# h stored and loaded by eight channels, composites loaded once and copied on chip, x loaded by whole strips

## Chip, cores and metric

One Trainium2 chip, 8 cores; each core runs the same program on one image of a batch of eight. The metric is the device time of the slowest core in microseconds. The cores of one die (0 to 3, 4 to 7) share their granted TensorE clock closely. Before the change: 1369.69 us, the median of three runs (1366.28 to 1381.23).

## What is computed

Per image, x is [64, 256, 256], float32; C = 256 hidden channels:

```python
x = conv(x, w_in) + b_in                    # 1x1, 64 -> 256 channels
xp = patches(x, 8, 8)                       # 8x8 patches
xp = irfft2(rfft2(xp) * fft_filter)         # one filter per channel
x = conv(unpatch(xp), w_dw, groups=256)     # 7x7 depthwise, 'SAME'
x = gelu(x + b_dw)
y = conv(x, w_out) + b_out                  # 1x1, 256 -> 64 channels
```

The filter on a patch is a circular convolution of 8x8, and the depthwise convolution follows it, so the kernel joins both into one matrix per channel, the "composite", from the pixels of a block to the pixels around it.

## The kernel before

Every float32 operand is split into a high part and a rest, and a product is three matmuls of such parts. The program has three stages.

**Stage 1, `conv_in_beside_composites`.** The image is cut into 16 strips of 16 rows, a strip into blocks of 16x8 pixels (128 pixels, the partitions of what follows). `load(u)` brings a strip of x in two DMAs, its left half to partitions 0 to 63 of `xs`, its right half to 64 to 127 (L178), in runs of 128 pixels. `split_strip` (L279) gives ACT (L323) and DVE (L354) the parts for `xsplit`: the high part stays in the own half of the partitions, the rest goes to the other half. PE multiplies by w_in (L238, L239; both halves of the partitions hold w_in), `put_pair` (L304, copies at L313) evicts to `h_first` for even strips and `h_last` for odd ones, and `store` (L182) writes a strip's h to DRAM in eight pieces, in runs of four channels x 32 blocks = 512 bytes. An eviction into `h_first` or `h_last` waits until the stores of the strip that was there have landed. The last strip stays in `h_last` in SBUF. In between PE, ACT and DVE build the composites (L258 to L275) and SP stores them by groups of four channels. All DMAs are on SP's queue, in an order written out in `steps`.

**Stage 2, `composites_applied_then_conv_out`, first part.** 256 channels in 64 groups of four. For each group k SP loads h (`load_h`, L516: 128 partitions x 15 strips x 4 channels x 32 blocks, two slots) and the composites (`load_e`, L510: three DMAs of 64 partitions, since lower and upper partitions need the same rows at different offsets, rows 0 to 13 below, 8 to 21 above, and rows 8 to 13 once more below at 16 to 21; three slots of `eraw`). POOL copies the 16th strip of h from `h_last` (`put_last`, L711). ACT converts the composites (`composite_hi`, L659), DVE subtracts for the rest (`composite_lo`, L736), POOL does so for the lowest rows (`elo_under`, L725). Per channel DVE makes `hi` (L768), `lo` (L776), `beside` (L777) and `low` (L781), and ACT the upper halves of `low` and `beside` (L651); these four tiles have three slots each. PE does 18 matmuls of 224 to 306 columns (L616), and ACT the gelu (L682) into `g`. `store_g` puts 16 pixels of each block into `direct` in SBUF and the others into DRAM.

SP's order for group k is: load h of k+2 (waits until DVE has finished with group k), load composites of k+4 (wait until DVE and POOL have finished with k+1), then store g of k, which waits for ACT's gelu of each channel. POOL's order: the last strip's h of k+1 (waits for DVE's L776 of the group before), then the subtractions of group k.

**Stage 3** loads the gelu'd channels and multiplies by w_out (L631), with bias on ACT and DVE (L702, L795).

## Time and profile before

| | |
|---|---|
| median of three runs | 1369.69 us |
| the profiled execution's own time | 1363.37 us |
| its span, core 7 (slowest) | 1361.6 us |
| PE / PE weight load busy | 90% / 80% |
| DVE / ACT / POOL busy | 79% / 73% / 8% |
| DMA moved | 338 MB, 248 GB/s on average |
| chain that ended last | DMA 29%, DVE 26%, PE 7% |

The page shows one execution on its slowest core. Busy shares are averages over three stages with different limits, so they name no bound by themselves; what is worth knowing is which wait ends last in each stage. A matmul's duration includes its way through a pipeline, so neighbours overlap and a busy PE is not PE at its peak. DVE's and ACT's operations are shown from start to end; one may start some tens of ns before its forerunner has ended.

### The profile page before, as it was taken

The numbers are of one execution on the slowest core, as the hardware profiler recorded it, in microseconds if no ns is written. First come the engines' busy times: TensorE is split into PE (matmuls) and PEld (weight loads), VectorE is DVE, ScalarE is ACT, GpSimd is POOL, SyncE is SP. The second block draws the span as 40 slices with busy tenths as digits, with TensorE's granted clock in tenths as the row PEclk, the third lists the DMA queues.
The fourth block names the chain that finished last, engine by engine and source line by source line (L and its number), as shares of the span: only waits on it lengthen the run. The fifth ranks groups of instructions, "written<-read, shape, count | busy, mean of one in ns | idle before, by whom it ended". The sixth has DMA issues, their size and how long they took to land.

```text
span 1361.6 us, 23444 instructions; the slowest of 8 cores (1343.5 to 1361.6 us)
## 1 busy us (share of the span) xinstructions
PE 1219.4 (90%) x8464; PEld 1089.8 (80%) x8464; DVE 1076.9 (79%) x1672; ACT 989.0 (73%) x1390; POOL 111.6 (8%) x197
## 2 busy tenths in 40 slices
PE   2999999999965999999989999989999978887776
PEld 2999999999965989898989999989999944433332
DVE  4657666676756989888989998988998969998887
ACT  2546555555635888878978887878888868887775
POOL 0000000000001111111112111111111100000000
PEclk9878887778876888788878887878887878998999
DMA  8499999899976988898989988889898679999994
GB/s 181 94 277 263 245 272 286 208 288 257 265 214 163 262 230 248 235 229 241 262 231 254 259 244 236 262 231 239 242 265 242 186 239 340 328 330 324 325 314 124
DMA packets 257240, 338.07 MB, mean 248 GB/s; under 512 B 14860, under 2 KB 199782, under 8 KB 250086
## 3 DMA queue, kind: packets, MB, share of 16 engines
q1 hardware_dynamic: 257126, 336.57, 88.6%
q8 instruction: 69, 1.13, 0.4%
q14 instruction: 45, 0.37, 0.1%
HBM read 174.77 MB, written 153.09 MB: 241 GB/s over the span
## 4 chain that ended last, share of the span: by engine, by line
DMA 29%; DVE 26%; PE 7%; issue 4%; ACT 3%; SPq 1%; ACTq 0%
DMA sp_h<-hidden 24%; DVE sp_lo L776 7%; DVE sp_hi L768 5%; DMA y<-h_last 5%; PE out_ps L616 4%; PE out_ps L631 3%; DVE sp_beside L777 3%; DVE sp_elo L736 3%; DVE h_last L795 3%; DVE out_graw L792 3%; DVE sp_low L781 3%; ACT out_ghi L699 2%; DMA sp_eraw<-composites 1%; DVE out_direct L792 1%; SPq L510 0%
## 5 line engine op out<-in xcount | busy, mean ns | idle before, releaser
L616 PE MATMUL out_ps<-sp_hi,sp_ehi 128*128 128x272 f32 (+1 forms) x1024 | 322.1, 315 | 48.9 <-DVE sp_low L781 48.9
L616 PE MATMUL out_ps<-sp_hi,sp_elo 128*128 128x272 f32 (+1 forms) x1024 | 316.9, 309 | 0.0
L616 PE MATMUL out_ps<-sp_lo,sp_ehi 128*128 128x272 f32 (+1 forms) x1024 | 316.6, 309 | 0.0
L616 PEld LDWEIGHTS out_ps<-sp_hi,sp_ehi 128*128 128x128 f32 x1024 | 224.7, 219 | 60.8 <-DVE sp_low L781 31.0
L651 ACT CAST sp_low<-sp_hi 64x512 fp32r<-64x512 f32 x256 | 164.5, 643 | 91.5 <-DVE sp_hi L768 85.8
L616 PE MATMUL out_ps<-sp_low,sp_ehi 128*48 128x238 f32 (+3 forms) x1024 | 227.6, 308 | 0.0
L616 PEld LDWEIGHTS out_ps<-sp_lo,sp_ehi 128*128 128x128 f32 x1024 | 227.1, 222 | 0.0
L616 PEld LDWEIGHTS out_ps<-sp_hi,sp_elo 128*128 128x128 f32 x1024 | 224.4, 219 | 0.0
L631 PE MATMUL out_ps<-out_ghi,out_w_parts 128*64 128x512 f32 x512 | 173.5, 422 | 50.6 <-DVE out_graw L792 41.6
L776 DVE SCALAR_TENSOR_TENSOR sp_lo<-sp_h,sp_b_in,sp_hi 128x512 fp32r<-128x512 f32 x256 | 192.2, 751 | 4.6
L682 ACT ACTIVATE sp_g<-out_ps,sp_b_dw 128x561 f32<-128x561 f32 x256 | 186.1, 727 | 8.9 <-PE out_ps L616 5.1
L768 DVE TENSOR_SCALAR sp_hi<-sp_h,sp_b_in 128x512 fp32r<-128x512 f32 x256 | 130.0, 508 | 68.0 <-DMA sp_h<-hidden 55.1
L238 PE MATMUL in_psx<-in_w_hi,in_xsplit 128*128 128x256 f32 x512 | 155.8, 330 | 22.5 <-DVE in_xsplit L354 15.5
L631 PEld LDWEIGHTS out_ps<-out_ghi,out_w_parts 128*64 128x64 f32 x512 | 65.2, 143 | 131.1 <-DVE out_graw L792 84.2
L651 ACT CAST sp_beside<-sp_hi 64x512 fp32r<-64x512 f32 x256 | 163.4, 638 | 0.0
L616 PE MATMUL out_ps<-sp_beside,sp_elo_under 128*48 128x238 f32 (+1 forms) x512 | 159.6, 312 | 0.0
L792 DVE TENSOR_TENSOR out_graw<-out_graw,out_ghi 128x1024 fp32r<-128x1024 f32 x112 | 136.3, 1227 | 23.6 <-ACT out_ghi L699 22.2
L239 PE MATMUL in_psx<-in_w_lo,in_xsplit 128*128 128x256 f32 x512 | 145.9, 310 | 0.0
L616 PEld LDWEIGHTS out_ps<-sp_low,sp_ehi 128*48 128x48 f32 x1024 | 139.0, 137 | 0.2
L238 PEld LDWEIGHTS in_psx<-in_w_hi,in_xsplit 128*128 128x128 f32 x512 | 115.5, 226 | 25.0 <-issue 17.9
L702 ACT ACTIVATE h_last<-out_ps,out_bias 64x512 f32<-64x512 f32 x64 | 82.3, 1286 | 51.4 <-PE out_ps L631 38.3
L239 PEld LDWEIGHTS in_psx<-in_w_lo,in_xsplit 128*128 128x128 f32 x512 | 116.1, 227 | 0.0
(68 smaller groups left out, 2037.3 us busy)
## 6 DMA issues: line engine op xcount, KB each, us to landing
sp_h<-hidden SPq DMA_DIRECT2D x64, 960.0 KB, 11.6
out_graw<-gelu SPq DMA_DIRECT2D x54, 1056.0 KB, 14.0
gelu<-sp_g SPq DMA_DIRECT2D x64, 726.0 KB
hidden<-in_h_first SPq DMA_DIRECT2D x64, 512.0 KB, 5.0
hidden<-h_last SPq DMA_DIRECT2D x56, 512.0 KB, 6.7
sp_eraw<-composites SPq DMA_DIRECT2D x128, 196.0 KB, 7.1
in_xs<-x SPq DMA_DIRECT2D x32, 512.0 KB, 8.5
y<-h_last SPq DMA_DIRECT2D x16, 1024.0 KB, 12.9
```

Of the source, the lines that this page charges most:

```text
L238: pe.matmul(out, lhs, real(whi[:, :]), start=True, stop=False)
L239: mm = pe.matmul(out, lhs, real(wlo[:, :]), start=False, stop=True)
L616: mm = pe.matmul(bank[0:reached, r0 + dy - t0:r1 + dy - t0, 0:cols], real(e.rearrange("p y x -> p (y x)")), real(v[:, c % V_SLOTS, r0:r1, ...
L631: mm = pe.matmul(y_ps[0:D, q % NB].rearrange("p (t c) -> p t c", c=BX), real(w_parts[:, f, a]), real(v[:, f]), start=i == 0, stop=i == len ...
L651: done = act.copy(real(t[64:128, c % V_SLOTS, :, PAD:PAD + BX]), src)
L682: act.activation(g[:, k % 2, j], ps[:, c % BUFS, AT:AT + TY * TROW].rearrange("p (t c) -> p t c", c=TROW)[:, :, 0:TX], ACT.Gelu, bias=b_dw ...
L702: act.activation(dst, src, ACT.Identity, bias=bias[:, 0:1]).then_inc(y_out[0], 1)
L736: dve.tensor_tensor(real(elo[:, k % E_SLOTS, :, dx, :, 0:cols]), comp, ehi[:, k % E_SLOTS, :, dx, 0:BLK_Y, 0:cols], ALU.subtract).then_inc ...
L768: dve.tensor_scalar(real(big), src, in_bias, None, ALU.add).then_inc(h_hi, 1)
L776: dve.scalar_tensor_tensor(real(rest), src, in_bias, big, ALU.add, ALU.subtract).then_inc(h_lo, 1)
L777: dve.tensor_copy(real(beside[0:64, slot, :, 2 * PAD:2 * PAD + BX]), hi[64:128, slot, :, inside]).then_inc(lower_dve, 1)
L792: dve.tensor_tensor(real(window(q)), window(q), ghi[:, q % HI_SLOTS], ALU.subtract).then_inc(g_lo, 1)
```

## The change

- DRAM's `hidden` is laid out by groups of eight channels (`HGRP`): h is stored in runs of 1024 bytes and loaded by 32 DMAs of 1920 KB. For channels 0 to 127 there are three slots, two of them lent from the upper half of `direct`, which is not written before channel 128; after that there are two, `h_own` and the part of `h_last` whose channels POOL has already copied. The first group comes in two DMAs of four channels.
- The composites of a group are loaded once, to partitions 64 to 127; POOL copies them to partitions 0 to 63 in two instructions, for group k+3 behind its subtractions of group k.
- A strip of x is loaded by one DMA of 64 partitions with 16 KB each, even strips to partitions 0 to 63, odd ones to 64 to 127; `split_strip` follows.

```diff
@@ -35,6 +35,7 @@
 GRP = 4
+HGRP = 8
 BANK = 512
@@ -138,7 +139,8 @@
         whi, wlo = n_.sbuf("w_hi", [128, C]), n_.sbuf("w_lo", [128, C])
-        xs = n_.sbuf("xs", [128, 2, BLK_Y, HW])
+        xs = n_.sbuf("xs", [128, BLK_Y, W])
         xsplit = n_.sbuf("xsplit", [128, 2, HALVES, SETS, PX])
@@ -175,16 +177,15 @@
                 wait(sp, x_lo, CUTS * (u - 1))
-                for f in range(HALVES):
-                    sp.dma_start(xs[64 * f:64 * f + D, u % 2],
-                                 x[:, u * BLK_Y:(u + 1) * BLK_Y, f * HW:(f + 1) * HW]).then_inc(x_loaded[u % 2], DMA)
+                first = u % 2 * 64
+                sp.dma_start(xs[first:first + D], x[:, u * BLK_Y:(u + 1) * BLK_Y, :]).then_inc(x_loaded[u % 2], DMA)
             def store(u, piece):
...
                 c0, c1 = piece * C // PIECES, (piece + 1) * C // PIECES
-                sp.dma_start(h_view[u, :, c0 // GRP:c1 // GRP, :],
-                             hs[u % 2][:, c0:c1, :].rearrange("p (g j) b -> p g (j b)", j=GRP)
+                sp.dma_start(h_view[u, :, c0 // HGRP:c1 // HGRP, :],
+                             hs[u % 2][:, c0:c1, :].rearrange("p (g j) b -> p g (j b)", j=HGRP)
                              ).then_inc(h_stored[u % 2], DMA)
@@ -279,11 +280,12 @@
             rows = slice(BLK_Y // 2 * top, BLK_Y // 2 * (top + 1))
-            eng.wait_ge(x_loaded[u % 2], (u // 2 + 1) * DMA * HALVES)
+            eng.wait_ge(x_loaded[u % 2], (u // 2 + 1) * DMA)
             wait(eng, mm_done, (u - 1) * SETS)
-            own, other = slice(64 * f, 64 * f + 64), slice(64 - 64 * f, 128 - 64 * f)
+            first = u % 2 * 64
+            own, other = slice(first, first + 64), slice(64 - first, 128 - first)
             blocks = xsplit[:, u % 2, f].rearrange("p b (r x) -> p r b x", x=BLK_X)
-            return (xs[own, u % 2, rows].rearrange("p r (b x) -> p r b x", x=BLK_X), blocks[own, rows],
+            return (xs[own, rows, f * HW:(f + 1) * HW].rearrange("p r (b x) -> p r b x", x=BLK_X), blocks[own, rows],
                     blocks[other, rows])
@@ -406,9 +408,12 @@
-    GROUPS, _, STORED, _, BX = h_dram.shape
+    H_GROUPS, _, STORED, _, BX = h_dram.shape
     BY = STORED + 1
     C, D = w_out_t.shape
+    GROUPS = C // GRP
+    HALF = H_GROUPS // 2
+    H_SLOTS = 3
     W = y.shape[2]
@@ -445,6 +450,13 @@
         bias = o.sbuf("bias", [D, 1])
+        mem = ExitStack()
+        lent = Stage(nc, sems, mem, "lent")
+        lent.sbuf("kept", [128, DIRECT, TY - 1, TX])
+        h_lent = lent.sbuf("h", [128, 2, BY, HGRP, BX])
+        mem.close()
         direct = o.sbuf("direct", [128, KH, DIRECT, TY - 1, TX])
@@ -454,7 +466,7 @@
         elo_under = n.sbuf("elo_under", [128, E_SLOTS, GRP, UNDER, BLK_X])
-        h = n.sbuf("h", [128, 2, BY, GRP, BX])
+        h_own = n.sbuf("h", [128, BY, HGRP, BX])
         hi, lo = n.sbuf("hi", [128, V_SLOTS, BY, ROW]), n.sbuf("lo", [128, V_SLOTS, BY, ROW])
@@ -463,14 +475,20 @@
         yb = h_last[0:2 * D].rearrange("p c b -> p (c b)")[:, 0:(TY - 1) * W].rearrange("p (t w) -> p t w", w=W)
+        in_last = h_last[:, 0:C // 2, :].rearrange("p c b -> p (c b)").rearrange("p (y j b) -> p y j b",
+                                                                               j=HGRP, b=BX)
+        h_slots = [(h_own[:], h_lent[:, 0], h_lent[:, 1])[k % H_SLOTS] for k in range(HALF)]
+        h_slots += [(in_last, h_own[:])[k % 2] for k in range(HALF, H_GROUPS)]
         ps = o.psum("ps", [128, BUFS, 2 * BANK])
...
         e_loaded = [n.sem(f"e_loaded{i}") for i in range(E_SLOTS)]
-        h_loaded, h_put = [n.sem(f"h_loaded{i}") for i in range(2)], n.sem("h_put")
+        h_loaded = [n.sem(f"h_loaded{i}") for i in range(H_SLOTS)]
+        h_early, h_put = n.sem("h_early"), n.sem("h_put")
         raw_zero, zero = n.sem("eraw_zero"), n.sem("zero")
...
         lower_dve, lower_act = n.sem("lower_dve"), n.sem("lower_act")
+        e_copied = n.sem("e_copied")
         e_hi, e_lo, e_under = n.sem("e_hi"), n.sem("e_lo"), n.sem("e_under")
@@ -487,6 +505,10 @@
         block = ctx.enter_context(nc.Block())
+        def free_from(k):
+            return HGRP * (k - H_SLOTS + 1 if k < HALF else k - 1)
         def window(q):
@@ -503,18 +525,17 @@
                 row = GRP * SPREAD
-                dst = eraw[:, k % E_SLOTS].rearrange("p r c x -> p (r c x)")
-                for parts, r0, y0 in ((slice(0, 64), 0, 0), (slice(64, 128), PATCH, 0), (slice(0, 64), BLK_Y, PATCH)):
-                    rows = SPREAD - y0
-                    sp.dma_start(dst[parts, r0 * row:(r0 + rows) * row],
-                                 e_dram[k][:, y0 * row:]).then_inc(e_loaded[k % E_SLOTS], DMA)
+                dst = eraw[64:128, k % E_SLOTS].rearrange("p r c x -> p (r c x)")
+                sp.dma_start(dst[:, PATCH * row:(PATCH + SPREAD) * row], e_dram[k]).then_inc(e_loaded[k % E_SLOTS], DMA)
             def load_h(k):
-                wait(sp, h_lo, GRP * (k - 1))
-                sp.dma_start(h[:, k % 2, 0:STORED].rearrange("p y j b -> p (y j b)"),
-                             h_dram[k].rearrange("p y j b -> p (y j b)")).then_inc(h_loaded[k % 2], DMA)
+                if k == HALF:
+                    sp.wait_ge(h_put, HALF)
+                else:
+                    wait(sp, h_lo, free_from(k))
+                sp.dma_start(h_slots[k][:, 0:STORED].rearrange("p y j b -> p (y j b)"),
+                             h_dram[k].rearrange("p y j b -> p (y j b)")).then_inc(h_loaded[k % H_SLOTS], DMA)
             def store_g(k):
@@ -551,7 +572,10 @@
                              ).then_inc(y_stored[r % 2], DMA)
-            load_h(0)
+            for j in range(0, HGRP, GRP):
+                sp.dma_start(h_slots[0][:, 0:STORED, j:j + GRP].rearrange("p y j b -> p y (j b)"),
+                             h_dram[0][:, :, j:j + GRP].rearrange("p y j b -> p y (j b)")
+                             ).then_inc(h_loaded[0] if j else h_early, DMA)
             for t, src in ((b_in, b_in_r), (b_dw, b_dw_r)):
@@ -563,8 +587,12 @@
             for k in range(GROUPS):
-                if k + 2 < GROUPS:
-                    load_h(k + 2)
+                kh, odd = divmod(k, HGRP // GRP)
+                if not odd:
+                    if kh + 2 <= HALF:
+                        load_h(kh + 2)
+                    elif HALF < kh + 1 < H_GROUPS:
+                        load_h(kh + 1)
                 if k + E_SLOTS + 1 < GROUPS:
@@ -653,7 +681,8 @@
             def composite_hi(k, d):
-                act.wait_ge(e_loaded[k % E_SLOTS], 3 * DMA * (k // E_SLOTS + 1))
+                act.wait_ge(e_loaded[k % E_SLOTS], DMA * (k // E_SLOTS + 1))
+                act.wait_ge(e_copied, 2 * (k + 1))
                 wait(act, mm_done, (k - E_SLOTS + 1) * GRP)
@@ -704,19 +733,28 @@
             def put_last(k):
-                wait(pool, h_lo, GRP * (k - 1))
-                wait(pool, e_under, 2 * (k - 1))
-                nc.gpsimd.tensor_copy(h[:, k % 2, STORED], h_last[:, k * GRP:(k + 1) * GRP, :]).then_inc(h_put, 1)
+                wait(pool, h_lo, free_from(k))
+                nc.gpsimd.tensor_copy(h_slots[k][:, STORED], h_last[:, k * HGRP:(k + 1) * HGRP, :]).then_inc(h_put, 1)
+            def copy_composites(k):
+                pool.wait_ge(e_loaded[k % E_SLOTS], DMA * (k // E_SLOTS + 1))
+                for rows, src in ((slice(0, SPREAD), slice(PATCH, ROWS_R)), (slice(BLK_Y, ROWS_R), slice(BLK_Y, ROWS_R))):
+                    nc.gpsimd.tensor_copy(eraw[0:64, k % E_SLOTS, rows], eraw[64:128, k % E_SLOTS, src]
+                                          ).then_inc(e_copied, 1)
             put_last(0)
+            pool.wait_ge(h_put, 1)
+            pool.wait_ge(raw_zero, 2)
+            for k in range(E_SLOTS):
+                copy_composites(k)
+            pool.wait_ge(e_copied, 2 * E_SLOTS)
             pool.wait_ge(zero, 13)
             for k in range(GROUPS):
-                if k + 1 < GROUPS:
-                    put_last(k + 1)
-                pool.wait_ge(h_put, min(k + 2, GROUPS))
+                if k % (HGRP // GRP) == 0 and k // (HGRP // GRP) + 1 < H_GROUPS:
+                    put_last(k // (HGRP // GRP) + 1)
+                    pool.wait_ge(h_put, k // (HGRP // GRP) + 2)
                 pool.wait_ge(e_hi, 2 * (k + 1))
@@ -725,6 +763,10 @@
                                             ).then_inc(e_under, 1)
+                if k + E_SLOTS < GROUPS:
+                    pool.wait_ge(e_under, 2 * (k + 1))
+                    copy_composites(k + E_SLOTS)
+                    pool.wait_ge(e_copied, 2 * (k + E_SLOTS + 1))
         @block.vector
@@ -754,11 +796,16 @@
                 k, j = divmod(c, GRP)
-                if j == 0:
-                    dve.wait_ge(h_loaded[k % 2], DMA * (k // 2 + 1))
-                    dve.wait_ge(h_put, k + 1)
-                src = h[:, k % 2, :, j, :]
+                kh, jh = divmod(c, HGRP)
+                if c == 0:
+                    dve.wait_ge(h_early, DMA)
+                    dve.wait_ge(h_put, 1)
+                elif c == GRP:
+                    dve.wait_ge(h_loaded[0], DMA)
+                elif jh == 0:
+                    dve.wait_ge(h_loaded[kh % H_SLOTS], DMA * (kh // H_SLOTS + 1))
+                    dve.wait_ge(h_put, kh + 1)
+                src = h_slots[kh][:, :, jh, :]
                 inside = slice(PAD, PAD + BX)
@@ -801,7 +848,7 @@
     e_dram = nc.dram_tensor("composites", [C // GRP, PATCH * PATCH, SPREAD * GRP * SPREAD], F32).ap()
-    h_dram = nc.dram_tensor("hidden", [C // GRP, 128, BY - 1, GRP, BX], F32).ap()
+    h_dram = nc.dram_tensor("hidden", [C // HGRP, 128, BY - 1, HGRP, BX], F32).ap()
     g_dram = nc.dram_tensor("gelu", [C, 128, BY * (BX + 1)], F32).ap()
```

## Rows read from the trace of the kernel before

**Rows 1.** All cores: median span and mean granted clock of the two dies.

```profile
die 0 (median of its cores): 1349.3 us, clock 0.961
die 1 (median of its cores): 1359.9 us, clock 0.831
```

**Rows 2.** Windows, core 7: stretch, busy of PE, PEld, DVE, ACT, POOL; clock, DMA, GB/s.

```profile
200.00:400.00 200.00, 193.13 (x1692) 190.39 (x1690) 130.53 (x163) 111.75 (x162) 0.00 (x0) 0.80 0.96 258
...
600.00:800.00 200.00, 193.75 (x1392) 188.76 (x1391) 178.71 (x347) 171.77 (x271) 33.85 (x59) 0.81 0.90 247
...
1120.00:1340.00 220.00, 179.14 (x667) 86.89 (x665) 196.14 (x167) 175.53 (x167) 0.00 (x0) 0.94 0.97 318
```

**Rows 3.** Instructions of L768, 450 to 1090 us, core 7, then core 0, with waits.

```profile
L768 DVE TENSOR_SCALAR sp_hi<-sp_h,sp_b_in x244: 487/489/867, 452.0 to 1086.2; 128x512 fp32r<-128x512 f32 x122
...
  DMA sp_h<-hidden: 55.1, 44
...
L768 DVE TENSOR_SCALAR sp_hi<-sp_h,sp_b_in x237: 486/489/909, 449.8 to 1074.3; 128x512 fp32r<-128x512 f32 x119
...
  DMA sp_h<-hidden: 64.0, 43
```

**Rows 4.** Timeline, core 7: first matmul of two channels, one more in between.

```profile
700.65 0.31 PE L616 MATMUL out_ps<-sp_hi,sp_ehi 128*128 128x272 f32 x1
...
705.58 0.31 PE L616 MATMUL out_ps<-sp_hi,sp_ehi 128*128 128x272 f32 x1
```

**Rows 5.** Timeline of DVE, core 7: start, duration, instruction.

```profile
707.71 0.69 DVE L736 TENSOR_TENSOR sp_elo<-sp_eraw,sp_ehi 128x512 fp32r<-128x512 f32 x1
...
736.96 0.61 DVE L768 TENSOR_SCALAR sp_hi<-sp_h,sp_b_in 128x512 fp32r<-128x512 f32 x1
737.49 1.07 DVE L736 TENSOR_TENSOR sp_elo<-sp_eraw,sp_ehi 128x512 fp32r<-128x512 f32 x1
...
746.80 0.60 DVE L768 TENSOR_SCALAR sp_hi<-sp_h,sp_b_in 128x512 fp32r<-128x512 f32 x1
```

**Rows 6.** Timeline of POOL, core 7.

```profile
407.81 0.29 POOL L711 COPY sp_h<-h_last 128x128 f32<-128x128 f32 x1 [4.17 <-DVE sp_beside L752]
...
736.73 1.27 POOL L725 TENSOR_TENSOR sp_elo_under<-sp_eraw,sp_ehi 64x144 fp32r<-64x144 f32 x2
```

**Rows 7.** Instruction groups of POOL by form: busy us, mean ns, idle before.

```profile
L725 POOL TENSOR_TENSOR sp_elo_under<-sp_eraw,sp_ehi 64x192 fp32r<-64x192 f32 x64 | 40.5, 634 | 4.8
L725 POOL TENSOR_TENSOR sp_elo_under<-sp_eraw,sp_ehi 64x144 fp32r<-64x144 f32 x64 | 35.9, 561 | 15.6 <-ACT sp_ehi L659 10.6
L711 POOL COPY sp_h<-h_last 128x128 f32<-128x128 f32 x64 | 34.4, 537 | 941.2 <-DVE sp_lo L776 534.9 <-POOLq L131 402.1 <-DVE sp_beside L752 4.2
L347 POOL MEMSET h_last<- 128x512 f32 x1 | 0.5, 524 | 0.3 <-POOLq L860 0.3
...
L860 POOL MEMSET const-float32-1.0<- 128x1 f32 x1 | 0.1, 100 | 0.0
```

**Rows 8.** DMA issues: count, KB each, median us from issue to landing.

```profile
sp_h<-hidden SPq DMA_DIRECT2D x64, 960.0 KB, 11.6
...
sp_eraw<-composites SPq DMA_DIRECT2D x128, 196.0 KB, 7.1
in_xs<-x SPq DMA_DIRECT2D x32, 512.0 KB, 8.5
...
sp_eraw<-composites SPq DMA_DIRECT2D x64, 84.0 KB, 10.2
```

**Rows 9.** Waits, core 7, whole span: us in total, times, longest.

```profile
PEld in_psx L238 <- ACT in_h_first L313: 7.1, 6, 2.7
...
PE in_psx L238 <- DVE in_h_first L313: 6.4, 6, 2.5
```

**Rows 10.** Window between the two stages, core 7, columns as in group 2.

```profile
403.00:424.00 21.00, 0.00 (x0) 0.00 (x0) 7.33 (x22) 3.87 (x6) 1.99 (x4) 0.50 0.82 202
```

**Rows 11.** Instructions of L777, 450 to 1090 us, core 7: ns min/median/max.

```profile
L777 DVE CAST sp_beside<-sp_hi x245: 422/423/428, 449.7 to 1087.5; 64x512 fp32r<-64x512 f32 x123
```

## Prediction

> **What bounds the kernel now.** I read the view of the cores first. The upper die (cores 4 to 7) runs at a mean granted clock of 0.831 and sets the time; the lower one has 0.961 and is only 10.6 us shorter [rows 1]. A seventh of clock buys one per cent of time, so TensorE is not what most of the kernel waits for. All sums below are made for core 7, whose span of 1361.6 us stands in an execution of 1363.37 us; the median of the three runs, 1369.69, is 6.3 us above it, and the forecast is carried over by adding the same difference.
>
> The windows by stage come next [rows 2]. In the first stage (to about 400 us) PE is busy 193.1 of 200 us on core 7 and the DMA engines 96% at 258 GB/s. In the second (composites applied, about 420 to 1090 us) PE is busy 193.8 of 200, DVE 178.7, and DMA 89% at 247 GB/s. In the last stage the same engines move 318 GB/s at 97%: the large runs there cost less time per byte. The change does not touch that stage.
>
> Then the second stage by channel. DVE's first instruction of a channel, L768, stands 244 times from 452.0 to 1086.2 us on core 7: 2.610 us a channel, 10.44 us for a group of four. In this stretch DVE waited 55.1 us for h (44 times), which is 0.90 us a group. Core 0 has 237 of them from 449.8 to 1074.3, that is 10.58 us a group, with 64.0 us of waits [rows 3]. So DVE, which waits for little but the h transfer, sets the pace on both dies. PE is just below: two channels begin 4.93 us apart when nothing stalls it (clock 0.81), 9.86 us a group [rows 4].
>
> **POOL and DVE.** A group in which DVE did not wait, from the L768 at 736.96 to that at 746.80, took 9.84 us; POOL's work of a group fell on top of it (its two subtractions are the 1.27 us at 736.73 [rows 6]). The subtraction L736 beside POOL took 1.07 us there; where POOL had finished, 0.69 [rows 5]. POOL's copy of 128 elements took 0.29 us while DVE was idle, at 407.81, and 0.54 on average in the stage [rows 6, 7]. So each of the two holds the other up. This is the price of the change.
>
> The Trainium skill (SBUF — State Buffer, "Who interferes with whom") says the same as a rule against the change: GpSimd and VectorE share a port pair, an operation holds it to its end and the other blocks. By that rule a POOL copy costs DVE the whole time that it moves data; the trace agrees in the 0.38 us that L736 loses.
>
> **The change, part by part.**
>
> *h in groups of eight, three slots.* 64 transfers of 960 KB become 32 of 1920 KB (the first one cut in two), and for the first 128 channels a third slot lets each start a whole group of eight before it is wanted. Today a transfer starts when its slot is released and lands 11.6 us later [rows 8], against the 9.84 us in which DVE uses up the other slot; that is the 0.90 us wait. With over 20 us of lead it goes: 0. For the last 128 channels there are two slots. The load is issued behind the stores of the group before, which SP's queue reaches when ACT's gelu is done: say 5 us into a 21 us group (one PE channel of 2.46 us, a gelu, the issues). 16 us are left for 1920 KB. At 11.6 us for the first 960 KB and 3 to 4 us more for the rest (960 KB at the 247 to 318 GB/s of [rows 2]), it lands after about 15: just in time. I take 0, and keep up to 3 us a load (15 loads, 45 us) for the range.
>
> *Composites once, copied by POOL.* The loads go from 196+196+84 KB a group [rows 8] to 196 KB, 280 KB less of about 2.6 MB (247 GB/s for 10.44 us), and SP issues one DMA for three. POOL gets two copies over 64 partitions, of 784 and 336 elements. The rate of a POOL operation: 512 elements of memset take 0.524 us and one takes 0.100, so 0.83 ns an element; the two-input subtractions of 144 and 192 elements differ by 73 ns for 48, 1.52 ns [rows 7]. A copy with one input is nearer to the memset: its 0.29 us for 128 elements leaves 0.18 fixed at 0.83. So the 1120 elements keep DVE out for up to 0.93 us. DVE also has gaps between its operations, and a copy begins in one: for two copies I take off 0.11 us each, which leaves 0.71. Bounds: 0 if it all fell beside DVE's work, 1.70 at 1.52 ns. The last row of h, put by POOL, is as many elements as before: 0.
>
> The Trainium skill (GPSIMD Engine Reference, "Elementwise — side-by-side cycle accounting") counts about 1.03 cycles an element for the simplest bodies and 2.6 for two inputs. By its 1.03 cycles at 1.2 GHz the copies would hold the port 0.96 us, an estimate that agrees with my choice.
>
> Sum: 9.84 + 0.71 = 10.55 us a group, 0.11 above today's 10.44. Over 63 groups **+7 us** on core 7; on core 0 (10.58) -2 us. The wait is removed and about as much is paid to POOL.
>
> *Order on SP and POOL.* POOL no longer waits for L776 of the group before, so the composites' under part comes earlier. But now load e(k+4) waits for POOL's subtraction of k+1, which queues behind the copy of k+3, which waits for load e(k+3). That loop is one transfer (7.1 us [rows 8]) plus about 3.5 us of POOL, near 10.6 us, against a period of 10.55; when h's 1920 KB go first it is longer, when they don't it is shorter, and two groups of lead lie between. Behind SP's wait stand the stores of g, behind POOL's wait the composites of PE. I take 0 and keep it as a rival.
>
> *h stored in runs of 1024 bytes instead of 512; x by one DMA per strip.* Same bytes, fewer packets, so DMA time falls in a stage that is at 96%. What can be gained there is what PE loses to it: PE and its weight loads waited 6.4 and 7.1 us for the evictions into h_first, which wait for stores [rows 9]. I take **-4 us**, bounds 0 and -13. x lands 8.5 us after issue [rows 8] and is wanted a strip (24 us) later, so one DMA of 1 MB to 64 partitions is hidden; only the first is on the path, where 1 us either way is allowed. The splits on ACT and DVE keep shape and number.
>
> *Between the stages.* From 403 to 424 us PE does nothing; DMA moves 202 GB/s [rows 10]. Two things change. Ahead of the third group's composites stand now 2 x 1.92 MB of h, 0.26 MB of biases and 3 x 0.20 MB of composites, 4.7 MB, which at 202 to 250 GB/s land 19 to 23 us after 403. And POOL copies all three groups before its first subtraction, without which PE can't begin: with DVE idle a copy pair is 0.84 + 0.46 = 1.3 us and the two subtractions 1.2. PE begins at 425 to 429 instead of 424; on DVE's side the second group's composites, wanted in channel 0, are as late. With two conversions and the first channel behind them I take **+5 us** (2 to 9).
>
> Together -4 + 5 + 7 = +8 us: 1371 in the terms of the profiled execution, **1378 us** in those of the median. (A change under 1% can't be told from none here.)
>
> **Rivals.**
>
> A. *POOL's copies cost DVE little.* They are large, and if they fit beside DVE's single-port phases, the group falls to the 9.86 us of PE: -0.58 x 63 = -37 us; with -4 + 5 the time is 1334. For it: the cast L777 was never longer than 0.428 us, whatever POOL did [rows 11]. Against it: L736. With a loss of 0.3 us the group is 10.14 and the time 1352. Chance 0.22, for all with a loss below some 0.35.
>
> B. *Copies at the two-input rate.* 9.84 + 1.70 = 11.54: +69 us, 1440. For it: the only POOL operations over 64 partitions in the trace are at that rate. This is the full form of the lock rule of the skill's page named above. With a rate halfway (1.2 us) it is 1408. Chance 0.16.
>
> C. *The composites or the second half's h come late.* One mechanism: everything is on one queue, and a transfer of 1920 KB stands ahead of 196 KB of composites; if that lands later than some 16 us after issue, PE or DVE stall 1 to 3 us every second group. 32 x 1 = +32 us: about 1410. For it: 960 KB already take 11.6. Against: 11% fewer bytes. Chance 0.16.
>
> D. *The transfer is no lighter* and h's wait stays (0.9 us a group on top of the copies): +57 us. With three slots nothing speaks for it in the first half. Chance 0.04.
>
> My forecast, a period between 10.3 and 10.7 us and a time of 1356 to 1390, has 0.42. The range of 1345 to 1420 leaves out A's lower part and B's upper. Faster by over 1% (below 1356): A, 0.22. Slower (above 1383): B, C and D with 0.36 less what of them is small, 0.02, and the upper 0.03 of mine: 0.37. Within 1%: 0.41.
>
> **What would show it.** DVE's wait for h (55.1 us) should be near 0 in the first 128 channels; L736, L781, L768 and L776 should each be longer on average, by 0.71 us a group together; two POOL copies of about 0.85 to 1.1 and 0.5 to 0.7 us a group should appear. If DVE's busy time in the stage is unchanged, A is right. If POOL's 784-element copy takes over 1.4 us, B. If PE waits for L725 or ACT for the copied composites, C. In the first stage the wait for the h stores should shrink, and PE's first matmul of the second stage come some 5 us later relative to the stage's start. What would make the forecast wrong most likely is the size of the loss per POOL element: 0.1 us a group is 6 us.

## The result and the profile after

The changed kernel took 1467.1 us (median of four runs), the kernel before 1367.99 us beside it: ratio 1.073, interval 1.065 to 1.081. That is some 89 us above the forecast of 1378 and outside its range. The first rows are the changed kernel's busy times on its slowest core, core 5.

```profile
span 1468.6 us, 23368 instructions; the slowest of 8 cores (1442.2 to 1468.6 us)
## 1 busy us (share of the span) xinstructions
PE 1187.8 (81%) x8464; PEld 1049.7 (71%) x8464; DVE 1127.5 (77%) x1672; ACT 989.8 (67%) x1390; POOL 210.6 (14%) x293
```

DVE has 50.6 us more work than before (1076.9), but the time grew by twice that, and its share of the span fell from 79% to 77%. So DVE's own work is not the bound. The windows (columns as in [rows 2]) show every engine idle more than before in the second stage:

```profile
379.00:407.00 28.00, 0.00 (x0) 0.00 (x0) 7.05 (x21) 3.87 (x6) 5.90 (x9) 0.50 0.69 171
600.00:800.00 200.00, 166.01 (x1146) 160.20 (x1147) 156.26 (x280) 139.44 (x219) 51.90 (x74) 0.90 0.63 170
```

Against [rows 2], PE is busy 166 of 200 us in place of 194, DVE 156 in place of 179, and the DMA engines 63% in place of 90%. Nothing is full. From PE's first to last matmul of the stage it is 757 to 788 us on the eight cores (664 to 675 before): 11.8 to 12.3 us a group against 10.4 to 10.5. The pause of PE ahead of the stage is 32 to 38 us, before 24 to 28. The first and the last stage hardly differ. What idle engines wait for is in the view of the waits (total us, times, longest), then that of SP's queue, whose L52 is the helper through which it waits for POOL ahead of a composites' load:

```profile
POOL sp_eraw L743 <- DMA sp_eraw<-composites: 570.4, 63, 17.1
PEld out_ps L644 <- issue: 146.6, 26, 35.1
PE out_ps L644 <- POOL sp_elo_under L763: 115.6, 25, 7.7
DVE sp_hi L815 <- PE out_ps L644: 77.6, 43, 7.4
```

```profile
SPq L52 <- POOL sp_elo_under L763: 413.7, 60, 16.3
```

POOL waits for the composites, SP waits for POOL before it loads the next composites, and PE waits for POOL. The chain that ended last gives the composites' DMA 29% of the span, the largest single item (before, it was h's load with 24%):

```profile
DMA sp_eraw<-composites 29%; PE out_ps L644 7%; DMA y<-h_last 4%; POOL sp_elo_under L763 4%; PE out_ps L659 3%; DVE h_last L842 3%; DVE out_graw L839 3%; POOL sp_eraw L743 2%; DVE sp_lo L823 2%; DVE sp_hi L815 2%; ACT out_ghi L728 1%; DVE sp_beside L824 1%; DMA h_last<-hidden 1%; DVE sp_elo L778 1%; DVE sp_low L828 1%
```

The loop can be followed step by step in the timelines of SP's queue and of POOL (start, duration; in brackets idle time before it):

```profile
605.73 0.91 SPq L537 DMA_DIRECT2D lent_h<-hidden  x1
610.34 0.48 SPq L529 DMA_DIRECT2D sp_eraw<-composites  x1
610.86 4.44 SPq L545 DMA_DIRECT2D out_direct<-sp_g  x4
615.35 1.08 SPq L550 DMA_DIRECT2D gelu<-sp_g  x2
628.06 0.49 SPq L529 DMA_DIRECT2D sp_eraw<-composites  x1
```

```profile
607.45 1.44 POOL L743 COPY sp_eraw<-sp_eraw 64x784 f32<-64x784 f32 x2 [5.92 <-DMA sp_eraw<-composites]
608.97 1.29 POOL L763 TENSOR_TENSOR sp_elo_under<-sp_eraw,sp_ehi 64x144 fp32r<-64x144 f32 x2
624.20 1.97 POOL L743 COPY sp_eraw<-sp_eraw 64x784 f32<-64x784 f32 x2 [13.94 <-DMA sp_eraw<-composites]
626.23 0.47 POOL L737 COPY lent_h<-h_last 128x256 f32<-128x256 f32 x1
626.79 1.20 POOL L763 TENSOR_TENSOR sp_elo_under<-sp_eraw,sp_ehi 64x144 fp32r<-64x144 f32 x2
634.32 1.45 POOL L743 COPY sp_eraw<-sp_eraw 64x784 f32<-64x784 f32 x2 [6.34 <-DMA sp_eraw<-composites]
635.85 1.81 POOL L763 TENSOR_TENSOR sp_elo_under<-sp_eraw,sp_ehi 64x144 fp32r<-64x144 f32 x2
```

SP issues the composites at 610.34, behind an h load of 1920 KB (605.73). POOL gets them at 624.20, 13.86 us later. It copies, puts the last row of h, subtracts, and is done at 627.99; at 628.06 SP may issue the next composites. No h load stands ahead of these, and they are there at 634.32, 6.26 us later. SP has nothing in its way from 616.43 on (615.35 + 1.08): it stands 11.6 us at the wait. The copies at 607.45 and 634.32 are two groups apart: 26.9 us, where two groups took 20.9 before.

This pair of turns is longer than most. Two issues behind an h load that are 24 pairs apart give the mean:

```profile
433.26 2.12 SPq L529 DMA_DIRECT2D sp_eraw<-composites  x1
1038.76 0.48 SPq L529 DMA_DIRECT2D sp_eraw<-composites  x1
```

605.5 us for 24 pairs are 25.2 us a pair. Over the same stretch POOL begins its copy on average 12.6 us after an issue behind an h load and 5.8 us after one of the others, and from there to the end of its subtractions it needs 3.8 and 3.2 us. These four legs add up to 25.4 us: the loop alone gives the period.

The terms of the forecast that can be read here, by form (busy us, mean ns of one, idle before):

```profile
L743 POOL COPY sp_eraw<-sp_eraw 64x784 f32<-64x784 f32 x64 | 65.7, 1027 | 570.4 <-DMA sp_eraw<-composites 570.4
L743 POOL COPY sp_eraw<-sp_eraw 64x336 f32<-64x336 f32 x64 | 45.5, 710 | 0.0
L824 DVE CAST sp_beside<-sp_hi 64x512 fp32r<-64x512 f32 x256 | 130.8, 511 | 8.0
L828 DVE CAST sp_low<-sp_lo 64x512 fp32r<-64x512 f32 x256 | 123.3, 482 | 0.0
```

The copies take 1.03 and 0.71 us; the forecast was 0.85 to 1.1 and 0.5 to 0.7. DVE's 50.6 us more over 64 groups are 0.79 us a group, forecast 0.71. The cast that was never longer than 0.428 us [rows 11] is now 0.511 us on average.

### The profile page after: what moved, and what is told of

The parts are those of the page before. It is cut to its first block, busy times and chain, and to the rows that moved or that the text cites. A ratio compares the mean times of both kernels' runs of the same rounds, so it can differ in the third digit from the quotient of the medians.

```text
span 1468.6 us, 23368 instructions; the slowest of 8 cores (1442.2 to 1468.6 us)
## 1 busy us (share of the span) xinstructions
PE 1187.8 (81%) x8464; PEld 1049.7 (71%) x8464; DVE 1127.5 (77%) x1672; ACT 989.8 (67%) x1390; POOL 210.6 (14%) x293
## 4 chain that ended last, share of the span: by engine, by line
DMA 35%; DVE 13%; PE 10%; POOL 7%; issue 7%; ACT 2%; SPq 1%; POOLq 0%; ACTq 0%
DMA sp_eraw<-composites 29%; PE out_ps L644 7%; DMA y<-h_last 4%; POOL sp_elo_under L763 4%; PE out_ps L659 3%; DVE h_last L842 3%; DVE out_graw L839 3%; POOL sp_eraw L743 2%; DVE sp_lo L823 2%; DVE sp_hi L815 2%; ACT out_ghi L728 1%; DVE sp_beside L824 1%; DMA h_last<-hidden 1%; DVE sp_elo L778 1%; DVE sp_low L828 1%
## 5 line engine op out<-in xcount | busy, mean ns | idle before, releaser
L644 PEld LDWEIGHTS out_ps<-sp_hi,sp_ehi 128*128 128x128 f32 x1024 | 213.2, 208 | 179.3 <-issue 146.6
L659 PE MATMUL out_ps<-out_ghi,out_w_parts 128*64 128x512 f32 x512 | 169.4, 413 | 61.0 <-DVE out_graw L839 50.0
L644 PEld LDWEIGHTS out_ps<-sp_hi,sp_elo 128*128 128x128 f32 x1024 | 213.9, 209 | 0.0
L644 PEld LDWEIGHTS out_ps<-sp_lo,sp_ehi 128*128 128x128 f32 x1024 | 212.8, 208 | 0.0
L743 POOL COPY sp_eraw<-sp_eraw 64x784 f32<-64x784 f32 (+1 forms) x128 | 107.6, 869 | 570.4 <-DMA sp_eraw<-composites 570.4
L239 PE MATMUL in_psx<-in_w_hi,in_xsplit 128*128 128x256 f32 x512 | 141.6, 305 | 33.1 <-DVE in_xsplit L356 14.4
L824 DVE CAST sp_beside<-sp_hi 64x512 fp32r<-64x512 f32 x256 | 130.8, 511 | 8.0
L240 PE MATMUL in_psx<-in_w_lo,in_xsplit 128*128 128x256 f32 x512 | 132.5, 288 | 0.0
L239 PEld LDWEIGHTS in_psx<-in_w_hi,in_xsplit 128*128 128x128 f32 x512 | 100.7, 197 | 37.0 <-issue 22.3
L828 DVE CAST sp_low<-sp_lo 64x512 fp32r<-64x512 f32 x256 | 123.3, 482 | 0.0
```

The source lines that it names most:

```text
L239: pe.matmul(out, lhs, real(whi[:, :]), start=True, stop=False)
L240: mm = pe.matmul(out, lhs, real(wlo[:, :]), start=False, stop=True)
L644: mm = pe.matmul(bank[0:reached, r0 + dy - t0:r1 + dy - t0, 0:cols], real(e.rearrange("p y x -> p (y x)")), real(v[:, c % V_SLOTS, r0:r1, ...
L659: mm = pe.matmul(y_ps[0:D, q % NB].rearrange("p (t c) -> p t c", c=BX), real(w_parts[:, f, a]), real(v[:, f]), start=i == 0, stop=i == len ...
L743: nc.gpsimd.tensor_copy(eraw[0:64, k % E_SLOTS, rows], eraw[64:128, k % E_SLOTS, src]).then_inc(e_copied, 1)
L824: dve.tensor_copy(real(beside[0:64, slot, :, 2 * PAD:2 * PAD + BX]), hi[64:128, slot, :, inside]).then_inc(lower_dve, 1)
```

## Experiments

Theory: the closed loop of composites' load, POOL copy, POOL subtraction and SP's wait costs most of the 99 us. Rivals: the copies hold DVE up; h by eight channels costs by itself (late loads, a longer start); the x strips cost in the first stage. Ratios are to the kernel before, run beside each.

**1. The loop opened: POOL subtracts for group k+1 ahead of the copy for k+3.**

```diff
+            subtract(0)
             for k in range(GROUPS):
                 ...                      # put_last as before
-                (subtractions of group k)
+                if k + 1 < GROUPS:
+                    subtract(k + 1)
                 if k + E_SLOTS < GROUPS:
                     copy_composites(k + E_SLOTS)
```

> The changed kernel with one thing moved on POOL: the subtractions of group k+1 come before the copies of group k+3, so that the load of composites k+4 no longer waits behind the landing of the load of k+3. Same work, same DMAs. Loop theory (load, copy, subtraction, next load is a closed chain that takes 12.46 us a group): the chain opens, the period falls to about 10.6 to 10.9 us, what DVE needs beside POOL, and the time to 1355 to 1380 us; POOL's time waiting for composites may stay, PE's waits for POOL's subtraction vanish. Port theory (the loss is DVE held up by POOL's copies): the copies are all there, so the time stays above 1440 us.

Measured 1399.67 us, ratio 1.022 (1.019 to 1.025): 67 us less for an order of instructions, but 20 us above the range expected for the loop alone. DVE's busy time is as high as ever (1131.9 us), so the copies' hold on DVE is not the 67 us. No wait of PE for POOL's subtraction is left among the large ones, and SP's wait for POOL fell from 413.7 to

```profile
SPq L52 <- POOL sp_elo_under L751: 17.3, 4, 15.8
```

The loop is shown. The 30 us that stay above the kernel before have another cause.

**2. The composites in three loads as before, no copies; h by eight and x by strips kept.**

```diff
-                dst = eraw[64:128, k % E_SLOTS]...
-                sp.dma_start(dst[:, ...], e_dram[k])...
+                for parts, r0, y0 in ((slice(0, 64), 0, 0), (slice(64, 128), PATCH, 0), (slice(0, 64), BLK_Y, PATCH)):
+                    sp.dma_start(...)
-            copy_composites(...)
+                    wait(pool, e_under, 2 * k)     # POOL's own subtractions, ahead of put_last
```

> The changed kernel with the composites as before: three loads a group, no copies on POOL; h by eight channels and x by whole strips stay. Both theories: the loss is gone. Loop theory and port theory together: period at PE's and DVE's own pace, 9.9 to 10.3 us, time 1335 to 1355 us, with DVE's waits for h only in the second half of the channels. If the time stays above 1400 us, h by eight or x by strips carries the loss instead, through the 1920 KB transfers.

Measured 1390.75 us, ratio 1.016 (1.010 to 1.021), 36 to 56 us above what was expected. Without any copy the kernel is still slower than before, so h by eight costs by itself (the x strips are the other candidate; experiment 8 clears them). The waits name where (this kernel's DVE):

```profile
DVE sp_hi L805 <- DMA h_last<-hidden: 29.5, 7, 6.4
DVE sp_hi L805 <- DMA sp_h<-hidden: 28.4, 8, 5.0
```

All fifteen are in the second half, where h has two slots. By the starts of POOL's subtractions on this core a group takes 10.4 us from group 0 to 32 and 11.2 from there to the last; in experiment 1 it is 10.3 and 11.7. The timelines around one such load (SP's queue, POOL, DVE; POOL's put of the last row waits for the same release of the slot as the load):

```profile
1024.07 0.90 SPq L541 DMA_DIRECT2D sp_h<-hidden  x1
```

```profile
1013.76 0.59 POOL L740 COPY sp_h<-h_last 128x256 f32<-128x256 f32 x1 [14.47 <-DVE sp_lo L813]
```

```profile
1039.66 0.49 DVE L805 TENSOR_SCALAR sp_hi<-sp_h,sp_b_in 128x512 fp32r<-128x512 f32 x1 [3.38 <-DMA sp_h<-hidden]
```

The slot was free at 1013.76, the load was issued at 1024.07, 10.3 us later, behind a composites' load and the stores of a whole group, and DVE had its data at 1039.66. The forecast had said 5 us.

**3. The composites' load ahead of h's on SP's queue, loop kept.**

```diff
+                if k + E_SLOTS + 1 < GROUPS:
+                    load_e(k + E_SLOTS + 1)
                 kh, odd = divmod(k, HGRP // GRP)
                 (load_h as in the changed kernel)
-                if k + E_SLOTS + 1 < GROUPS:
-                    load_e(k + E_SLOTS + 1)
```

> The changed kernel with SP's order turned in even groups: the load of composites k+4 is issued before the load of h, not behind it. The loop stays closed, but no 1920 KB stand ahead of 196 KB. If what matters is that transfer ahead (landing 14 to 18 us after, against 6.3 us in the other groups), each turn of the loop takes about 6.3 + 3.7 = 10 us and the time falls to 1375 to 1400 us. If the loop is slow for another reason, or the port sets the pace, the time stays above 1440 us. h is issued later, so DVE's waits for h in the second half may grow over the 47 us that they are now.

Measured 1400.4 us, ratio 1.023 (1.019 to 1.026), the upper end of what was expected and as good as opening the loop. The loop is still there (SP waits 249.2 us for POOL) but turns faster. A pair of turns (SP's queue, then POOL):

```profile
642.85 0.49 SPq L529 DMA_DIRECT2D sp_eraw<-composites  x1
643.39 0.57 SPq L537 DMA_DIRECT2D sp_h<-hidden  x1
650.71 0.49 SPq L529 DMA_DIRECT2D sp_eraw<-composites  x1
```

```profile
646.80 1.67 POOL L743 COPY sp_eraw<-sp_eraw 64x784 f32<-64x784 f32 x2 [4.02 <-DMA sp_eraw<-composites]
660.51 1.68 POOL L743 COPY sp_eraw<-sp_eraw 64x784 f32<-64x784 f32 x2 [9.87 <-DMA sp_eraw<-composites]
```

The composites ahead of h are there after 3.95 us. The next ones are issued 7.3 us behind h and still take 9.8 us. From 424 to 750 us a pair takes 21.7 us (legs 4.3 + 3.8 + 10.2 + 3.2), against 25.2 in the changed kernel. So the 1920 KB still delay every second load, but the load lands 2.4 us sooner than right behind them, and the first half is still paced by the loop. In the second half DVE waits for h again (42.1 us).

**4. The kernel before with the copies alone (one load of composites, h by four).**

```diff
-                for parts, r0, y0 in (...three...):
-                    sp.dma_start(...)
+                sp.dma_start(dst[:, PATCH * row:(PATCH + SPREAD) * row], e_dram[k])...
+                    copy_composites(k + E_SLOTS)      # behind POOL's subtraction of k
```

> The kernel before with one part of the change alone: composites loaded once and copied by POOL; h in groups of four and x in halves as before. Loop theory: every turn has 960 KB of h ahead of its 196 KB, and in this order POOL's subtraction also waits for DVE's group; a turn is 8 to 10 us of transfer and 3.7 us of POOL, so the period is 12 to 13.5 us and the time 1460 to 1550 us. Port theory alone: 0.8 us a group on DVE's path, 1400 to 1425 us. If composites once were harmless without h by eight, it would be 1370 us or less.

Measured 1429.4 us, ratio 1.043 (1.040 to 1.046): between the two forecasts, 31 us below that of the loop and 4 us above that of the copies' hold on DVE. The waits decide for the loop: SP waits 347.7 us for POOL, and from 460 to 1000 us the legs (7.8 us of transfer, 3.8 of POOL) add up to 11.6 us, against a period of 11.3 to 11.6 us a group over the stage. The transfer was forecast at 8 to 10 us. So copies and loop together cost 60 us behind 960 KB of h; no run opens the loop in this kernel to part them. PE waits for POOL here too:

```profile
PE out_ps L613 <- POOL sp_elo_under L736: 80.9, 40, 4.8
```

**5 and 6. In the second half, h's load one group of four earlier, ahead of the odd group's stores,** on the kernel of experiment 1 (with copies) and on that of 2 (three loads).

```diff
                 if not odd:
                     if kh + 2 <= HALF:
                         load_h(kh + 2)
-                    elif HALF < kh + 1 < H_GROUPS:
-                        load_h(kh + 1)
+                elif HALF < kh + 2 < H_GROUPS:
+                    load_h(kh + 2)
```

> The version with POOL's subtraction ahead of its copy (1399.7 us), and in the second half, where h has two slots, each load of h is issued one group of four channels earlier: ahead of the stores of the odd group instead of behind them. In that version the first 32 groups took about 10.4 us each and the last 32 about 11.7; in the second half the load was issued 10 to 11 us after its slot was free. Theory (what is left of the loss is mostly this late issue): the second half comes down to about 10.5 us a group, 32 x 1.2 = 38 us less at most, so 1362 to 1375 us, and DVE's waits for h of the second half fall from about 50 us to under 10. Rival (the second half is slow because POOL's copies and gelu's stores crowd it): less than 10 us gained, 1390 to 1400.

> The same move of h's load on the version that loads the composites in three pieces as before (1390.75 us, no copies on POOL). Theory: its last 32 groups go from 11.3 to 11.7 us to about 10.4, so 1355 to 1365 us; and the difference to the kernel with copies that gets the same move prices the copies against the two loads that they save: with 0.79 us more of DVE busy a group it is up to 50 us if DVE sets the pace, near 0 to 10 us if the copies fall in DVE's slack. Rival (h by eight costs through the traffic itself): stays above 1380.

Measured 1356.3 us (ratio 0.994, 0.990 to 0.997) and 1344.92 us (0.984, 0.977 to 0.991): 43 and 46 us less than without the move (by the ratios 2.8 and 3.2%, 39 and 43 us). Both gained more than expected, and both are a little faster than the kernel before, by 0.6% and 1.6%. DVE's waits for h are gone in both. The window from 600 to 800 us, with copies and then with three loads:

```profile
600.00:800.00 200.00, 188.02 (x1367) 172.73 (x1366) 193.88 (x342) 169.25 (x267) 62.19 (x86) 1.00 0.73 212
```

```profile
600.00:800.00 200.00, 190.46 (x1425) 184.56 (x1424) 185.56 (x355) 176.01 (x277) 29.51 (x47) 0.97 0.86 244
```

With copies DVE is busy 193.9 of 200 us: it is the bound (experiment 11 tests this), and all eight cores take the same 669 us for the stage (668.5 to 669.6), 10.45 us a group. With three loads it is 645 to 656 us. Of the 46 us that the copies add to DVE (1132.6 against 1086.5), 13 to 24 us reach the stage's end; the rest falls into time in which DVE is otherwise idle.

**7. In addition to 5, the first three composites ahead of h's second group.**

```diff
-            load_e(0)
+            for k in range(E_SLOTS):
+                load_e(k)
             load_h(1)
-            for k in range(1, E_SLOTS + 1):
-                load_e(k)
+            load_e(E_SLOTS)
```

> The kernel with the subtraction ahead and h's load earlier, and in addition the first three composites are loaded ahead of h's second group of eight (1920 KB). Theory: PE's pause between the first two stages, 32 to 38 us with this change and 25 to 28 us before, comes back to 25 to 29 us: 6 to 9 us less than the same kernel without this edit. Rival (the pause comes from POOL's six copies at the start or from the first h loads): within 2 us of it.

Measured 1353.82 us, ratio 0.992 (0.988 to 0.996); the interval overlaps that of 5. PE's pause is 28 to 32 us (mean of the cores 29.7) against 32 to 39 in 5 (35.5), so the order is worth about 6 us in the traces, the lower end of the 6 to 9 expected; the times (2.5 us) can't tell it from nothing.

**8. The kernel before with the x strips alone** (the edits of `xs`, `load` and `split_strip` from the change).

> The kernel before with the x strips of the change alone (one DMA of 64 partitions with 16 KB each in place of two of 8 KB). The prediction's term is -4 us (0 to -13) out of the first stage's short PE waits. Theory: 1362 to 1370 us, the first stage ends 0 to 5 us earlier and the others don't change. Rival (a strip now loads 64 partitions alone, which the DMA engines fill worse): 1370 to 1380.

Measured 1365.05 us, ratio 0.9985 (0.996 to 1.001): no difference. PE ends the first stage at 381 to 385 us here and at 375 to 378 in 5, where h is also stored in runs of 1024 bytes. The first stages of these two kernels differ in nothing else, so the few us gained there come from h's stores, not from x, as far as one trace of each can tell.

**9. The order of 7 on the kernel of 6.**

> Composites in three loads, as before, h by eight with its load one group earlier in the second half (1344.9 us), and in addition the first three composites ahead of h's second group. Theory: PE's pause between the first two stages falls from 35 to 40 us to the 25 to 28 us of the kernel before, since here POOL copies nothing at the start: 1333 to 1340 us, ratio to the kernel before 0.975 to 0.982. Rival (the pause is set by something else, as 28 to 31 us with copies and this order show): 1340 to 1345.

Measured 1345.42 us, ratio 0.982 (0.978 to 0.985): not told apart from 6, and above the 1333 to 1340 expected. PE's pause is 26 to 35 us (mean 30.7), where 25 to 28 was expected. The two are the best kernels of the study, about 1.7% under the kernel before.

**10. The changed kernel with h's load earlier and the loop kept** (the edit of 5 alone).

> The changed kernel (1467 us) with h's load one group earlier in the second half and nothing else: POOL's subtraction still stands behind its copy, so the loop of POOL, SP and the composites' load is closed. With the loop open the same move gave 43 us (1399.7 to 1356.3). Theory (loop and late h load add up, since a 1920 KB load stands ahead of every second composites' load in both halves): about 30 to 43 us less, 1424 to 1437. Rival (in the second half the two delays hide each other): under 15 us less, 1452 or more.

Measured 1464.38 us, ratio 1.068 (1.063 to 1.073), which overlaps the changed kernel's own interval. The rival holds: the late h load is hidden behind the loop. So the 67 us of experiment 1 are not the whole price of the loop: with h's load earlier, opening it is worth 108 us (1464.38 against 1356.3), and the two faults together cost less than the sum of each alone (111 us against 108 and 43). The loop's waits are all there (core 2):

```profile
POOL sp_eraw L743 <- DMA sp_eraw<-composites: 559.1, 63, 19.6
PE out_ps L644 <- POOL sp_elo_under L763: 88.4, 24, 6.4
```

**11. The kernel of 5 with each of POOL's copies made twice.**

```diff
+                for again in range(2):
+                    if again:
+                        pool.wait_ge(e_copied, 4 * k + 2)
                     for rows, src in (...):
                         nc.gpsimd.tensor_copy(...)
```

> The kernel with the subtraction ahead and h's load earlier (1356.3 us), in which POOL makes each copy of the composites twice. With one copy DVE is busy 46 us more than with three loads (1132.6 against 1086.5 us) and a group takes 10.45 us against 10.15. Theory (DVE sets the pace once it is held up, and there is no slack left): the second copy costs what it adds to DVE, about 45 us, 1390 to 1405. Rival (most of it still falls in slack, as 28 of the first 46 us did): 10 to 25 us, 1366 to 1381.

Measured 1408.64 us, ratio 1.028 (1.024 to 1.033). The stage takes 713 to 714 us on all cores, 44 us more than in 5, and DVE is busy 44 us more (1176.7 against 1132.6): once DVE is the bound, a copy costs the stage one for one what it takes from DVE. The whole time grew by 52 us (3.5% by the ratios, 48 us), slightly past the 1390 to 1405 expected; the rival (10 to 25 us) is out.

## Why the prediction was wrong

The step that failed is "Order on SP and POOL", taken at 0 and kept as a rival. The loop was named rightly, and so were POOL's 3.5 us a turn (3.8 and 3.2 measured). Three things were not:

- *The transfer was mis-sized.* "One transfer (7.1 us)" was the landing time before, where at most 960 KB stood ahead. Measured are 12.6 us behind h's 1920 KB and 5.8 us without, 9.2 on average. The forecast saw the two cases ("longer", "shorter") and let them cancel; they don't, as a pair of groups pays the sum of both. With POOL's legs it is 25.4 us a pair, not 2 x 10.6 (25.2 by the issues; 23.6 to 24.6 as the mean of the whole stage with its first and last groups).
- *"Two groups of lead lie between."* In a closed loop lead is no cover. Each load waits, by way of POOL, for the load before it, so the period is at least the sum of the legs, whatever lies between. The forecast's own 10.6 against 10.55 already said that nothing was to spare.
- *What hangs behind the wait.* SP's wait also holds the stores of g, and the next h load behind them.

Rival C had the right place (PE waiting for L725's successor, one queue, 1920 KB ahead of the composites) but priced it at 32 x 1 us, as a lateness of single transfers that land later than 16 us. They landed after 12.6 us on average and the kernel lost time all the same. As a loop it is 67 us when removed alone and 108 us with h's load earlier (experiments 1 and 10).

A second step, hidden in the changed kernel by the first (experiment 10), was mis-sized: the second half's h load, "say 5 us into a 21 us group", is issued 10.3 us after its slot is free. With the loop open it costs 39 to 46 us (experiments 5 and 6), about all of the 45 us that were kept for the range. The count stopped at the gelu of one channel; the stores that stand ahead wait for the gelus of a whole group of four.

What held:

- *Copies.* DVE's loss was forecast at 0.71 us a group; 0.79 in the changed kernel, 0.72 in experiment 5 against 6, 0.69 for the second set in 11. The Trainium skill (SBUF — State Buffer, "Who interferes with whom") says that where a cast in one of VectorE's two-port modes and GpSimd want the shared ports at once, whoever issued first has them for the whole instruction and the other is blocked. The trace agrees: the cast L824 takes 0.424 us in the median and up to 1.100 beside a copy that began before it.
- *Between the stages*, +5 us with 2 to 9: PE's pause grew by about 8 us (means of the cores 26.5 and 34.7), of which the order of the loads is some 6 (experiment 7).
- *The first stage*, -4 us: about 5 by the ends of PE's work (372 to 381 us, against 377 to 386 on the lower die before).
- *h with three slots*: DVE has no wait for h in the first half.

What came out near by luck: the period with copies, 10.55 forecast, is 10.45 once the two faults are mended. But its two terms were both off. The 9.84 us without waits were read from one group; without copies and without waits for h the runs take 10.1 to 10.25 us a group (experiment 6). And of the 0.72 us that the copies take from DVE only 0.2 to 0.4 us reach the period. The two errors cancel.

Rival A rested on the cast L777, "never longer than 0.428 us, whatever POOL did" [rows 11]. That row did not show that a cast goes free. From 430 to 1100 us before the change every meeting of the two looked like this (DVE, then POOL, core 7):

```profile
430.05 0.42 DVE L777 CAST sp_beside<-sp_hi 64x512 fp32r<-64x512 f32 x1
430.08 0.55 POOL L711 COPY sp_h<-h_last 128x128 f32<-128x128 f32 x1 [11.50 <-DVE sp_lo L776]
```

The cast had begun 0.03 us earlier in all 63 meetings, so it was POOL that was held: 0.55 us for a copy that took 0.29 alone [rows 6]. In the changed kernel (core 5) both orders occur:

```profile
607.47 1.10 DVE L824 CAST sp_beside<-sp_hi 64x512 fp32r<-64x512 f32 x1
734.38 0.42 DVE L824 CAST sp_beside<-sp_hi 64x512 fp32r<-64x512 f32 x1
734.40 1.10 POOL L743 COPY sp_eraw<-sp_eraw 64x784 f32<-64x784 f32 x1 [5.95 <-DMA sp_eraw<-composites]
```

At 607.47 POOL's copy had begun 0.02 us earlier (607.45, above) and the cast took 1.10 us; at 734.38 the cast came first and took 0.42. Over the same stretch L824 took 0.57 us or more in all 53 meetings in which POOL was first, and 0.42 in the 6 in which it was not.

## What to carry to other kernels

When a change lets an engine's wait depend on a transfer whose issue waits for that same engine, write the loop down, add its legs for each kind of turn, and compare the sum with the period; lead says nothing about it. Where the legs differ from turn to turn, add them; don't take one typical value. If the sum is not clearly under the period, change the order of the instructions so that what releases the next load stands ahead of what waits for the last one: here that was worth 67 us, and 108 with the second fault mended, without touching the work. A load that is issued "when its slot is free" is issued when its queue gets there, so count every wait of what stands ahead of it.

## What the runs showed of the hardware

- A pair of POOL copies over 64 partitions (784 and 336 elements, about 1.7 us together beside a busy DVE) takes 0.69 to 0.79 us from DVE. Casts of one input lose to it (L824 and L828, up to 1.10 us) as subtractions do (L778, up to 1.33).
- A cast on DVE and a copy on POOL that meet are not shared out: the one that began first runs at its own length (0.42 us for the cast), the other is held (the cast up to 1.10 us, a POOL copy of 128 elements 0.55 in place of 0.29). So an operation that was never lengthened in a trace may only always have come first.
- Composites of 196 KB issued right behind 1920 KB of h are in use 12.6 us after issue on average (13.9 in the pair shown), without it 5.8; issued 7.3 us behind h they still took 9.8 (experiment 3). The 1920 KB themselves take 15 to 16 us with the DMA engines 63% busy, so an idle share of the DMA engines is no promise of a short landing time.
- The kernel whose DVE is the bound has cores that agree within 0.2% in the stage (668.5 to 669.6 us); with three loads, where no engine is as full, they spread over 1.7% (645 to 656).
- The granted clock was 0.50, the lower of its two levels, in PE's pause between the stages. From 600 to 800 us its mean was 0.90 in the changed kernel, where PE was busy 166 us of 200, 1.00 in experiment 5 (188), 0.97 in experiment 6 (190) and 0.81 on core 7 before (194). More busy time of PE did not go with a higher or a lower clock throughout.
